# Attention probabilities turned by VectorE 32x32 blocks and a round trip through device memory, and three phase openings rebuilt

### What is the reference?

```python
# L0 and L3: layernorm, self attention (16 heads of 64), layernorm, cross attention, layernorm, gated feed forward
h = layernorm(x, g1, b1);  x = attention(h, h, Wq, Wk, Wv, Wo, bo) + x
h = layernorm(x, g2, b2);  x = attention(h, context, Wq2, Wk2, Wv2, Wo2, bo2) + x
h = layernorm(x, g3, b3);  u, gate = split(h @ Wp + bp);  x = (u * gelu(gate)) @ W2 + b2 + x
# attention
sim = einsum('bihd,bjhd->bhij', q, k) * scale
attn = softmax(sim, axis=-1)
out = einsum('bhij,bjhd->bihd', attn, v).reshape(b, n, HEADS * D_HEAD) @ Wo + bo
# L1: 8 heads of 256 against the context, with a mask, then layernorm of (out + x)
score = einsum("bhqd,bhkd->bhqk", Q, K) / sqrt(256);  attn = softmax(where(mask, score, -inf))
# L2: layernorm, cross attention (16 heads of 64), residual
```

### What was edited?

The 40 attention groups no longer turn probabilities on TensorE. VectorE transposes the 32x32 blocks of each quad within SBUF, the core writes the unit of two quads (512 KB) to device memory, waits for it, and reads it back with four transfers in runs of 1 KB that set the blocks in their places. The product with V reads the result with a stride between heads. The order of work on all engines is rearranged for it. The raw weights of L1 are copied at the start from device memory to device memory, in runs of 128 B, into an order in which VectorE's block transposes, set into the last two groups of the feed forward, turn them; TensorE's transposes of them go, and the products begin sooner and use four PSUM banks. The opening of the feed forward, the first projection and the tiles of the first group of L1 are reordered. L1's own probabilities are still turned on TensorE.

```diff
-        return 12 - 4 * (ph == L1PH + 1) + context_uses(ph) + (PREP_USES[ph] if ph == 0 else 0)
-    return 10 if KIND[ph] == L1 else 0
+        return 12 - 4 * (ph == L1PH + 1) + context_uses(ph)
+    return 6 if KIND[ph] == L1 else 0
...
+def units_before(ph, g):
+
+    return 2 * UNITS // 2 * (GROUPS * sum(attends(p) for p in range(ph)) + g)
...
-        PA = big[:, 4 * CH:6 * CH].rearrange("p (i n) -> p i n", i=4)
+        PA = big[:, 4 * CH:6 * CH].rearrange("p (v n) -> p v n", v=2)
+        PA_heads = big[:, 4 * CH:6 * CH].rearrange("p (v i s h b) -> p v i s h b", v=2, i=4, s=2, h=4, b=32)
+        PT_blocks = PT[:, :, :].rearrange("p a b -> p (a b)").rearrange("p (j s h b) -> p s h j b", j=4, s=2, h=4, b=32)
...
-                yield raw_q1, w[0].rearrange("(c p) n -> p c n", p=P)
-                yield raw_k1[:, 0, :], w[1][0:P, :]
-                yield raw_k1[0:DB, 1, :], w[1][P:DC, :]
-                yield raw_k1[DB:P, 1, :], w[1][P:DC, :]
+                yield raw_q1, blocks[0].rearrange("p h j a -> p (h j a)")
+                yield raw_k1, blocks[1].rearrange("p h j a -> p (h j a)")
...
+        blocks = [nc.dram_tensor(f"blocks_{w}", (P, 2 * H1, n, 32), F32, kind="Internal").ap()
+                  for w, n in (("q", D // 32), ("k", DC // 32), ("v", DC // 32))]
+
+        def weight_turns():
+
+            moves = [(q_turned[n], raw_q1[:, chunk(n)], (raw_loaded, raw_due(L1PH))) for n in range(4)]
+            moves += [(k_turned[:, chunk(n)], raw_k1[:, chunk(n)], (raw_loaded, raw_due(L1PH))) for n in range(3)]
+            for n in range(3):
+                a, b = 2 * DC * V_HEADS[n], 2 * DC * V_HEADS[n + 1]
+                to = raw[:, 5 * CH + a:5 * CH + b] if n < 2 else big[:, 0:b - a]
+                moves.append((to, raw_v1[:, a:b], (big_loaded, 32)))
+            return moves
+
+        WEIGHT_TURNS = 10
+
+        def turns_weights(ph, g, m):
+
+            if ph + 1 != L1PH or not isinstance(g, int):
+                return ()
+            return {GROUPS - 2: {6: (0,), 7: (1, 2)},
+                    GROUPS - 1: {m: (m + 3,) for m in range(7)}}.get(g, {}).get(m, ())
...
+            def move_unit(ph, g, u):
+
+                n = units_before(ph, g) + u
+                sp.wait_ge(blocks_turned, 2 * n + 2)
+                sp.dma_start(units[u, :, :], PT[:, :, :].rearrange("p a b -> p (a b)")).then_inc(unit_out, 16)
+                sp.wait_ge(unit_out, 16 * n + 16)
+                rows = units[u, :, :].rearrange("(i a) (j r) -> j a i r", i=4, j=4)
+                for j in range(4):
+                    sp.dma_start(PA[32 * j:32 * (j + 1), u % 2, :].rearrange("a (i r) -> a i r", i=4),
+                                 rows[j, :, :, :]).then_inc(unit_back, 16)
...
+                    if turned(nxt[0]):
+                        load_context(*nxt)
+                    move_unit(ph, g, 2)
+                    move_unit(ph, g, 3)
+                    if opens(g):
+                        sp.wait_ge(wa_split, wa_due(ph, A_CHUNKS[ph]))
+                        load_weights(ph + 1, slice(0, first_rows(ph + 1)))
+                    if proj:
+                        move_unit(*proj, 0)
+                        if reloaded(nxt[0]):
+                            sp.wait_ge(g_full, uses_before(ph, g) + 12)
+                            fetch_context(nxt[1])
+                        move_unit(*proj, 1)
+                    if turned(nxt[0]):
+                        for k in (0, 1):
+                            sp.wait_ge(g_drained[k], halves_before(ph, g) + body_uses(ph, left) // 2)
+                        keep_context(nxt[1])
+                    if opens(g):
+                        sp.wait_ge(wb_split, wb_due(ph, B_CHUNKS[ph]))
+                        load_weights(ph + 1, slice(first_rows(ph + 1), None))
                 if ph == LAST:
                     for n in (0, 1) if opens(g) else (g,):
                         sp.wait_ge(merged, merges_before(ph, n) + 2)
...
+            for to, name in zip(blocks, WEIGHTS[L1PH]):
+                src = t[name].rearrange("(j b) (h i a) -> i b h j a", b=32, i=4, a=32)
+                for i in range(4):
+                    sp.dma_start(to[32 * i:32 * i + 32, :, :, :], src[i, :, :, :, :]).then_inc(blocks_kept, 16)
...
-            def drain_turned(ph, g, i):
-
-                dve.wait_ge(t_full, quads_before(ph, g) + i + 1)
-                dve.tensor_copy(PA[:, i % 4, :], psS[i % 4][:, :]).then_inc(pt_ready, 1)
+            def turn_blocks(ph, g, i):
+
+                n = units_before(ph, g) + i // 2
+                dve.wait_ge(p_ready, quads_before(ph, g) + i + 1)
+                if not isinstance(n, int) or n > 0:
+                    dve.wait_ge(unit_out, 16 * n)
+                if i % 2 and (not isinstance(n, int) or n > 1):
+                    dve.wait_ge(pv_done, quads_before(ph, g) + i - 3)
+                dve.transpose(PT_blocks[:, i % 2, :, :, :],
+                              Pr[:, i % 4, :].rearrange("p (h j b) -> p h j b", h=4, j=4)).then_inc(blocks_turned, 1)
...
-            def turn_probabilities(ph, g, i):
-                qb = quads_before(ph, g)
-                ps = psS[0 if KIND[ph] == L1 else i % 4]
-                pe.wait_ge(p_ready, qb + i + 1)
-                if KIND[ph] == L1 and i >= 1:
-                    pe.wait_ge(pt_ready, qb + i)
+            def turn_probabilities(g, i):
+                ps = psS[0]
+                pe.wait_ge(p_ready, quads_before(L1PH, g) + i + 1)
+                if i >= 1:
+                    pe.wait_ge(pt_ready, 4 * g + i)
                 for h in range(4):
                     ins = pe.transpose(ps[:, h * P:(h + 1) * P], Pr[:, i % 4, h * P:(h + 1) * P], ident[:, :])
                 ins.then_inc(t_full, 1)
@@ -1586,6 +1673,28 @@
...
+            def first_project():
+
+                def pass_of(k, f, w, x, start=False, stop=False):
+                    for c in range(2):
+                        at = c * CH + (2 * k + f) * P
+                        ins = pe.matmul(psG[k][:, f * GT:(f + 1) * GT], w[:, at:at + P], x[:, c, :],
+                                        start=start and c == 0, stop=stop and c == 1)
+                    return ins
+
+                pe.wait_ge(left_rounded, 2)
+                pe.wait_ge(x_turned, 2)
+                for k in range(2):
+                    pass_of(k, 0, WAh, cTh, start=True)
+                    pe.wait_ge(left_split, 2)
+                    pass_of(k, 0, WAl, cTh)
+                pe.wait_ge(first_split, 2)
+                for k in range(2):
+                    pass_of(k, 0, WAh, cTl, stop=True)
+                    pass_of(k, 1, WAh, cTh, start=True)
+                    pass_of(k, 1, WAl, cTh)
+                    pass_of(k, 1, WAh, cTl, stop=True).then_inc(g_full, 1)
...
-                    pe.wait_ge(pt_ready, qb + 2 * j + 2)
+                    pe.wait_ge(unit_back, 64 * (units_before(ph, g) + j) + 64)
...
+                                moving = PA_heads[:, j % 2, :, e, 2 * b + p, :]
                                 ins = pe.matmul(psO[j % 2][e * HD:(e + 1) * HD, at:at + P],
-                                                V[:, b, h * HD:(h + 1) * HD], PA[:, 2 * (j % 2) + e, at:at + P],
+                                                V[:, b, h * HD:(h + 1) * HD], moving,
                                                 start=True, stop=True)
...
-                for i in range(2 if late else 4):
-                    turn_probabilities(ph, g, i)
-                if opens(g) and opening_uses(ph):
+                if late:
                     pe.wait_ge(second_split, 2 * (ph > 0) + 2)
-                pe.wait_ge(g_drained[1], hb - turned(proj[0]))
-                for k in range(4):
+                piece(0)
+                piece(1)
+                scores(ph, g, 1)
+                for k in range(2, 6 if late else 2):
                     piece(k)
-                    if late and k < 2:
-                        turn_probabilities(ph, g, 2 + k)
                 weigh(0)
                 weigh(1)
-                scores(ph, g, 1)
-                for k in range(4, 8):
+                for k in range(6 if late else 2, 8):
                     piece(k)
-                turn_probabilities(ph, g, 4)
-                turn_probabilities(ph, g, 5)
+                scores(*proj, 0)
                 piece(8)
-                turn_probabilities(ph, g, 6)
-                turn_probabilities(ph, g, 7)
                 piece(9)
                 weigh(2)
                 weigh(3)
-                scores(*proj, 0)
                 piece(10)
                 piece(11)
                 tail()
@@ -1803,7 +1900,7 @@
                 def weigh(i):
 
                     b = i // 2
-                    pe.wait_ge(pt_ready, qb + i + 1)
+                    pe.wait_ge(pt_ready, 4 * g + i + 1)
                     if i == 0:
...
-                def turn(n):
-                    h, s = n % H1, n % 2
-                    if 2 <= n < H1:
```

(131 more changed lines are left out.)

270 lines of the change are left out of this document (139 added, 131 removed).

### Where does the old version spend its time?

How to read it: one execution, slowest core, us unless ns; L and a number is a source line. 1 busy time by engine, 2 the same in 40 slices (tenths; PEclk the granted TensorE clock), 3 DMA queues, 4 the chain that set the end, 5 groups by cost and what they waited for, 6 DMA issues and landing times.

```text
span 1977.7 us, 48883 instructions
## 1 busy us (share of the span) xinstructions
PE 1949.2 (99%) x17536; PEld 1814.2 (92%) x17536; DVE 1368.6 (69%) x3708; ACT 1103.6 (56%) x4030; POOL 563.6 (28%) x552
## 2 busy tenths in 40 slices
PE   7999999999999999999999999999999999999999
PEld 6999999999999988888889999999999999999999
DVE  7776677777786643555678777776666777778765
ACT  5555566565663434545456656655555656566543
POOL 1232233232443310101113323332232322234433
PEclk9999999999999999999999999999999999999999
DMA  4200000201005020000002000011000020000000
GB/s 153 92 0 0 0 18 17 97 16 32 12 8 169 0 86 27 11 5 11 17 1 108 22 11 21 2 40 47 0 0 0 23 76 22 11 21 2 12 16 17
DMA packets 35892, 60.45 MB, mean 31 GB/s; under 512 B 6592, under 2 KB 24000, under 8 KB 34240
## 3 DMA queue, kind: packets, MB, share of 16 engines
q1 hardware_dynamic: 35344, 57.68, 9.1%
q10 hardware_dynamic: 432, 1.21, 0.2%
HBM read 52.59 MB, written 6.29 MB: 30 GB/s over the span
## 4 chain that ended last, share of the span: by engine, by line
PE 93%; DVE 4%; ACT 1%; DMA 1%; issue 1%; POOL 0%; SPq 0%; ACTq 0%; DVEq 0%; POOLq 0%
PE psG L1519 12%; PE psG L1521 11%; PE psG L1520 11%; PE psS L1617 8%; PE psS L1565 8%; PE psO L1654 7%; PE psO L1519 5%; PE psO L1521 5%; PE psO L1520 5%; PE psS L1521 2%; PE psS L1520 2%; PE psS L1519 2%; PE psO L1811 1%; PE psG L1531 1%; PE psS L1786 1%; PE psS L1790 1%
## 5 line engine op out<-in xcount | busy, mean ns | idle before, releaser
L590 POOL TENSOR_TENSOR Pr<-Pr,rsum 128x512 f32<-128x512 f32 x352 | 372.1, 1062 | 1214.7 <-DVE rsum L1113 1212.4
L693 ACT ACTIVATE Pr<-psS,negmax 128x128 f32<-128x128 f32 x1408 | 496.5, 394 | 114.6 <-DVE negmax L1093 114.6
L1519 PE MATMUL psG<-hTh,WAh 128*128 128x256 f32 x1120 | 329.1, 294 | 1.4 <-issue 1.0
L693 ACT ACTIVATION_READ_ACCUMULATOR Pr<-psS,negmax 128x1 f32 x1408 | 329.8, 234 | 0.0
L1521 PE MATMUL psG<-hTh,WAl 128*128 128x256 f32 x1120 | 316.5, 283 | 0.0
L1520 PE MATMUL psG<-hTl,WAh 128*128 128x256 f32 x1120 | 316.4, 283 | 0.0
L1093 DVE TENSOR_REDUCE negmax<-psS 128x4 f32<-128x512 f32 x352 | 222.7, 680 | 98.6 <-PE psS L1617 97.8
L1519 PE MATMUL psO<-WBh,Oh 128*128 128x256 f32 x864 | 252.0, 292 | 0.0
L1521 PE MATMUL psO<-WBh,Ol 128*128 128x256 f32 x864 | 244.3, 283 | 0.0
L1520 PE MATMUL psO<-WBl,Oh 128*128 128x256 f32 x864 | 244.2, 283 | 0.0
L1519 PEld LDWEIGHTS psG<-hTh,WAh 128*128 128x128 f32 x1120 | 213.9, 191 | 8.7 <-issue 1.6
(11 more groups left out here) (184 smaller groups left out, 4369.5 us busy)
## 6 DMA issues: line engine op xcount, KB each, us to landing
cTh<-kept_hi SPq DMA_DIRECT2D x16, 256.0 KB, 2.7
cTl<-kept_lo SPq DMA_DIRECT2D x16, 256.0 KB, 3.0
cRaw<-in_ctx SPq DMA_DIRECT2D x16, 192.0 KB, 2.5
raw<-in_L_xattn_Wq SPq DMA_DIRECT2D x3, 1024.0 KB, 4.9
raw<-in_L_xattn_Wo SPq DMA_DIRECT2D x3, 1024.0 KB, 13.0
raw<-in_L_xattn_a_Wo SPq DMA_DIRECT2D x2, 1024.0 KB, 14.4
kept_hi<-cTh SPq DMA_DIRECT2D x8, 256.0 KB, 2.1
kept_lo<-cTl SPq DMA_DIRECT2D x8, 256.0 KB, 2.3
```

What stands on the lines that cost most here:

```text
L590: pool.tensor_tensor(p4, p4, rsum[:, i % 4, :].unsqueeze(2).to_broadcast([P, 4, P]), ALU.mult).then_inc(p_ready, 1)
L693: ins = act.activation(Pr[:, i % 4, h * P:(h + 1) * P], scores[:, h * P:(h + 1) * P], ACT.Exp, bias=negmax[:, i % 4, h:h + 1], accum_out=e ...
L1519: pe.matmul(ps, lh, rh, start=start, stop=False)
```

### How fast was the old version?

| | |
|---|---|
| median of 3 runs | 1979.68 us (1979.34 to 1982.01) |
| profiled execution, its own time | 1979.87 us |
| profiled span | 1977.7 us, granted clock 1.00 |
| busy: PE, PEld | 1949.2 us (99%), 1814.2 us (92%) |
| busy: DVE, ACT, POOL | 1368.6 us (69%), 1103.6 us (56%), 563.6 us (28%) |
| DMA | 60.45 MB, mean 31 GB/s |
| chain that ended last | PE 93%, DVE 4%, ACT 1%, DMA 1%, issue 1% |

### What was expected?

TensorE was taken to bound the attention groups, busy all the time from 100 to 450 us. The sum was 1979.7 - 161 + 32 - 15 - 3 + 25 = 1858 us, with a range from 1798 to 1920 us.

### Faster or slower?

Change in run time: +4.1%.

The changed kernel takes 2060.8 us (median of 4, 2054.3 to 2072.6) against 1980.5 us: it is slower, ratio 1.0412 with a 95% interval of 1.0362 to 1.0461. I had forecast 1858 us, in a range from 1798 to 1920 us. The profiled execution took 2063.0 us (span 2060.8 us).

A forecast was written before the change was run, and what follows sets the result against it.

The forecast's parts named there:

- Traffic: Rival in a follow-up: unit transfers themselves slow the engines or lower the clock; within 2% of 2060 us without waits.
- The new order of work with the strided operand: Rival in a follow-up: work order, VectorE's load or strided operand cost the time; 1950 us or more without moves.
- 32 for the trips: Attention groups: latency of units going out and back, 0.8 us put back a group, 32 us.
- 25 for the first units: Start: 5 MB copy in 128 B runs, about 41,000 pieces queued ahead of the first units; 25 us, no row prices it.
- 161, 15 and 3: Savings: probability turns in 40 groups 161 us; opening of L1 15 us; first projection and feed forward 3 us.
- 12 for the weights: Opening of L1: 96 weight transposes go from TensorE, 126 ns each, 12 us.
- fit into the 29.3 us: Attention groups: VectorE's 24 us, eight copies becoming eight block transposes, fit what a 33.3 us group would have left.
- about 7 us: A unit's round trip: 2.9 us each way by a line through two transfer sizes, plus issue of five transfers.
- some 10 us: Attention groups: a unit's maxima, exponentials, scaling and transposes before its trip need some 10 us.
- about 16 us of TensorE work: Attention groups: TensorE work counted between the scores and the unit's last product, set against preparation and trip.
- 15 us at the opening of L1: Opening of L1: 96 weight transposes leave, 12 us, with some of the waits between them; 15 us saved.
- The other side: Round trips take twice 7 us, TensorE waits 7 us in 40 groups: about 2106 us; slower by over 0.2%, chance 0.09.

### Why was the prediction wrong?

The main cause of the slowdown: in each attention group, the last of the four units of probabilities (512 KB each) came back from device memory after TensorE had run out of other work, and the clock fell behind these waits. The changed kernel takes 2060.8 us. With only the read back and TensorE's wait for it taken away it took 1935.9 us, with the write and VectorE's wait gone as well 1893.4 us, and before the change it was 1980.5 us. So the new program without its moves is 87 us faster than the old one, and the moves cost 167 us: 125 with the read back and TensorE's wait for it, 42 with the write and VectorE's wait for its one buffer, 24 of these before the first residual addition.

The wait, and what it drew after it. In the five attention phases, the changed kernel has 79 us more of idle TensorE and 75 us more at the lower clock, worth 38 us, than the program with the write alone; these 117 us account for the 115 us by which the phases are longer. The sizes are small in each group: 1.86 us ahead of the last unit, in 39 of 40 groups. That the length of the trip is what counts was shown by reading the unit back in one transfer instead of four, same bytes, same waits (the blocks are then not set in their places): the last unit's trip went from 7.7 to 6.1 us and the kernel from 2060.8 to 1962.3 us. Two rivals fell. Traffic: with the same bytes moving and nobody waiting for them, three of five attention phases were as fast as without any (within 1.1 us), and the 31 us in the other two went with a wait for the kept context behind the moves. The new order of work with the strided operand: without the moves it runs at 1893.4 us, though it has 36 us of new waits for VectorE's drains, and the product with the strided operand is busy for 157.7 us, 157.8 before.

The sum missed by 203 us. Of these, 110 lie in the moves: they cost 167 us, and I had put on 32 for the trips and 25 for the first units. The other 93 lie in the rest: my other terms make 1801 us (1979.7 less 161, 15 and 3), and 1893.4 was measured. TensorE's busy time fell there by 128 us and not by 173 (161 for the probabilities and 12 for the weights), and its idle time rose by 42 us where I had let it fall by 6.

Point by point:

- *"4.03 us a group; with 40 such groups, 161 us leave TensorE."* The right mechanism, mis-sized. I divided the busy time of the turning matmuls by their number, 126 ns. That busy time includes, for each short run of them, the part of the last one that overlaps what comes next: in the trace before, 8 in a row took 1.04 us and 16 in a row 1.91, so one more costs 109 ns, and from start to start the mean was 102 ns. Without the moves TensorE's busy time fell by 128 us, for these and the 96 turns of weights together. The share of the probabilities in it, by number, is 119 us, where I had 161.
- VectorE's 24 us a group *"fit into the 29.3 us"* that a group would have left. VectorE's load was right (a transpose 0.70 us, busy 1407 us against 1369), but a load that fits can still come late: TensorE waited 36 us for its drains of projections, even without any move. Whether VectorE's order or something else delays them, no run shows.
- *A unit takes "about 7 us", after "some 10 us", against "about 16 us of TensorE work"; "so I put back 0.8 us a group, 32 us."* This is the step that failed. The three figures were near: the trip took 7.05 us in the median; the transposes of a group's last unit ended 10.9 us after its scores (9.4 without the moves); and TensorE had 17.0 us of other work in the self attentions and 15.8 in the cross attentions. But I set a mean unit against the work, where the last unit of the group decides, and its trip took 7.7 us. In one group of the self attention of L3 its transposes ended 10.8 us after the last score matmul; VectorE had waited 1.95 us of that for the write of the unit before, a wait that I had put at nothing. With 7.8 us behind that, the product could start 18.6 us after the scores, and TensorE had 17.5 us of work. So TensorE waited for the last unit 1.3 us a group in the self attentions and 2.2 us in the cross attentions, not 0.8. And I took a wait to cost its own length: it costs that, and then the clock, which I had put at nothing. In the attention phases the moves cost 130 us (1205.4 to 1335.5), 3.3 us for each of 40 groups.
- *15 us at the opening of L1.* Right: from the last residual addition of the feed forward to the first score of L1 it was 46.4 us and is 31.0. But the stretch as a whole did not get shorter (360.5 to 363.0 us): from the last group's L1 scores to L2's first addition it takes 88 us instead of 70. Of these 18 us, 9 go with the moves (without them it takes 79), so that the first units of L2 are late there too; the other 9 are in the program without its moves as well, and what makes them stays open.
- *25 us for the copies in runs of 128 B, for the units that wait behind them.* Near, and the right mechanism: making the copies in long runs gave 19.5 us. It is above all the issuing that takes the time: SyncE needs 42 us to issue the twelve short-run copies, so that the first unit, turned at 37.0 us, leaves at 55.3. The first addition comes 35 us later than before the change (103.8 against 68.5 us); with the copies in long runs it comes at 85.7, and without any moves at 73.2, though the short runs are still there.
- *The other side*, "TensorE then waits 7 us in each of 40 groups", because each trip takes twice my 7 us, named the right mechanism with the wrong lever: the trip did not have to double. A budget missed by 1 to 2.5 us was enough.

The clock fell where TensorE had waited: in the attention phases it was idle for 126 us and 82 us were at the lower clock; without the moves it was 36 us and 3 us. By the Trainium skill, "TensorE: Matmul & The Clock Gate", Part 1, the clock is set by how busy the engine has lately been. The traces agree: with 14 transposes of no use put into the wait for the last unit, the time at the lower clock fell from 124 to 71 us and the kernel from 2060.8 to 2045.2 us.

### What carries over to other kernels?

Work taken from the bounding engine and replaced by a trip through memory pays only if the trip's last item fits into the work that the engine still has in front of its use: lay out that budget for the latest item, from the end of the work that feeds it, with the buffer waits in it, and keep a margin. Look also at the engine that issues the transfers: many short runs hold it, and whatever stands behind them. A bounding engine's idle microsecond is paid more than once where its clock follows its activity; here 79 us of idle time came with 38 us more. When a change wins in busy time and loses in the end, take away the waits and keep the rest: one such run split a net of +80 us into -87 and +167.

### What did the runs show of the hardware?

- The granted clock fell to 1.2 GHz again and again behind short waits: in the attention phases of the changed kernel TensorE was idle for 126 us of 1335, with at most 4.1 us at a time ahead of a last unit, and 82 us were at the lower clock. Before, it was idle there for 2 us, and the clock never fell before the last instruction. Useless transposes in the gaps won back more than they cost (2060.8 to 2045.2 us).
- Four transfers of 128 KB in runs of 1 KB took 1.73 us to issue, 0.43 us each; with one of 512 KB in rows of 4 KB instead, the last unit's trip of 7.7 us was 1.6 us shorter.
- A copy from device memory to device memory in runs of 128 B held SyncE for 3.5 us in the mean; in long runs it held it for 1.0 us. The DMA engines were busy nearly all that time, and no run shows whether the issue of short runs is slow by itself.
- A write of 512 KB to device memory landed after 2.6 us in the median, and after 3.3 us when it was issued just behind the reads of another unit; 2.6 is less than the 2.9 I took from a line through 256 KB and 2048 KB. The Trainium skill, "DMA: Bandwidth & Descriptors", section "Anatomy of one DMA", gives a fit of 2.0 us and bytes over 436 GB/s for transfers issued from GpSimd; by it the estimate would be 3.2 us, and the measurement decides.
- 5.2 MB copied from device memory to device memory in runs of 128 B, beside the other first loads, kept the DMA engines 99% busy for the first 50 us and cost 19.5 us against long runs.
- 147 GB/s of traffic from 100 to 450 us, where it was 21 before, left the duration of the other engines' instructions nearly as it was: maxima 679 and 682 ns from 250 to 450 us, and over the whole run exponentials 394 and 391 ns, scalings on GpSimd 1062 and 1042 ns.
